# First attention of a fused transformer kernel: weights loaded as rows and turned on TensorE, two key chunks written in place, mask fills on VectorE and GpSimd

**Profile.** The page is one execution under the profiler, slowest core; times in us unless marked ns, Lnnn a source line. Parts: engine busy times, 40 slices in busy tenths (PEclk is TensorE's granted clock), DMA queues, the critical chain, the costliest instruction groups (busy, mean ns, idle before and its releaser), DMA issues. The chain is left out here.

```text
span 657.1 us, 15436 instructions; the slowest of 8 cores (652.4 to 657.1 us)
## 1 busy us (share of the span) xinstructions
PE 605.0 (92%) x5582; PEld 359.3 (55%) x5582; DVE 454.6 (69%) x1084; ACT 457.5 (70%) x1302; POOL 292.8 (45%) x437
## 2 busy tenths in 40 slices
PE   5679999999999969689999999999999999999877
PEld 3334322452222336256777777677777777777635
DVE  3378999889888763576776667675766676676355
ACT  2279999899999955365666767575666676776434
POOL 2102214233545500246465655657667667644224
PEclk9599999999999999989999999999999999999979
DMA  6225830000000000100000001000000000000000
GB/s 110 83 63 125 265 86 18 1 2 2 1 1 1 1 1 1 37 1 1 2 1 1 2 1 34 1 2 1 1 2 1 22 21 1 2 2 1 1 1 17
DMA packets 25729, 15.21 MB, mean 23 GB/s; under 512 B 14387, under 2 KB 23477, under 8 KB 25526
## 3 DMA queue, kind: packets, MB, share of 16 engines
q1 hardware_dynamic: 25654, 14.22, 8.6%
HBM read 10.67 MB, written 0.26 MB: 17 GB/s over the span
## 5 line engine op out<-in xcount | busy, mean ns | idle before, releaser
L791 ACT ACTIVATE a_e<-a_score,a_neg_max 128x256 f32<-128x256 f32 (+1 forms) x416 | 189.8, 617 | 17.6 <-DVE a_neg_max L886 17.5
L1677 DVE TENSOR_SCALAR_CACHE_REDUCE a_e<-a_score,mask_fill 128x577 f32<-128x577 f32 (+1 forms) x128 | 131.7, 1048 | 46.6 <-PE a_score L1460 46.6
L886 DVE TENSOR_REDUCE a_neg_max<-a_score 128x2 f32<-128x512 f32 (+1 forms) x208 | 136.9, 683 | 35.4 <-PE a_score L688 34.2
L1621 POOL TENSOR_SCALAR a_e<-a_e,a_recip 128x1601 f32<-128x1601 f32 x64 | 102.0, 1604 | 125.2 <-DVE a_recip L1689 125.2
L791 ACT ACTIVATION_READ_ACCUMULATOR a_e<-a_score,a_neg_max 128x1 f32 (+1 forms) x416 | 132.0, 351 | 0.0
L1524 ACT ACTIVATE a_eT<-a_bank 128x512 f32<-128x512 f32 (+1 forms) x160 | 77.6, 534 | 43.9 <-PE a_bank L1425 43.8
L1531 ACT ACTIVATE a_e<-a_e,a_least 128x1601 f32<-128x1601 f32 x64 | 103.6, 1622 | 1.6 <-DVE a_least L1684 1.6
L1425 PE MATMUL a_bank<-ident,a_e 128*128 128x128 f32 (+1 forms) x832 | 99.4, 276 | 2.8 <-POOL a_e L1621 2.8
L1437 PE MATMUL a_bank<-a_eT,v 128*64 128x128 f32 (+1 forms) x1664 | 98.0, 275 | 0.7 <-DVE a_eT L1653 0.7
L1437 PEld LDWEIGHTS a_bank<-a_eT,v 128*64 128x64 f32 (+1 forms) x1664 | 90.2, 137 | 13.8 <-issue 12.7
L1425 PEld LDWEIGHTS a_bank<-ident,a_e 128*128 128x128 f32 (+1 forms) x832 | 89.6, 140 | 7.1 <-issue 3.1
(11 more groups left out here) (219 smaller groups left out, 662.7 us busy)
## 6 DMA issues: line engine op xcount, KB each, us to landing
a_k_op<-a_k_parts SPq DMA_DIRECT2D x28, 100.1 KB, 2.2
a_mask_i<-in_mask_BxSxS_ik SPq DMA_DIRECT2D x2, 1089.0 KB, 9.3
a_mask_i<-in_mask_BxSxS_ik SPq DMA_DIRECT2D x2, 512.0 KB, 7.6
a_ctx_rows<-in_ctx SPq DMA_DIRECT2D x2, 512.0 KB
a_wkv_in<-in_L_xattn_Wkv SPq DMA_DIRECT2D x1, 1024.0 KB
a_ctx_rows<-in_ctx SPq DMA_DIRECT2D x2, 256.0 KB, 3.1
a_wq_in<-in_L_xattn_Wq SPq DMA_DIRECT2D x1, 512.0 KB
a_w_e_in<-in_L_ffn_ew SPq DMA_DIRECT2D x1, 512.0 KB
```

The source lines that it names most:

```text
L791: ex = nc.scalar.activation(e[n % SLOTS][0:r, i, :], score[w % SCORES][0:r, i % 2, :], ACT.Exp, bias=neg_max[n % SLOTS][0:r, i:i + 1], acc ...
L886: nc.vector.tensor_reduce(neg_max[n % SLOTS][0:r, w % 2 * 2:w % 2 * 2 + 2], score[w % SCORES][0:r, :, :], AX.X, ALU.max, negate=True).then ...
L1621: nc.gpsimd.tensor_scalar(x, x, recip[u % SLOTS][:, 0:1], 1.0, ALU.mult, ALU.mult).then_inc(s_norm, 1)
L1677: nc.vector.tensor_scalar(e[u % SLOTS][:, w], taken(i, half), sh.mask_fill[:, b * QT + q:b * QT + q + 1], None, ALU.add, ALU.min, accum_ou ...
```

**Timings so far.**

| what | us |
|---|---|
| median of 3 executions | 658.63 |
| lowest, highest | 658.55, 659.26 |
| the profiled execution: its own time | 658.92 |
| the profiled execution: span of its slowest core | 657.1 |
| spans of its cores | 652.4 to 657.1 |
| busy, whole span: TensorE, VectorE, ScalarE, GpSimd | 605.0, 454.6, 457.5, 292.8 |

**Task.**

```python
Q = jnp.einsum('bsd,hdk->bhsk', query, Wq) + bq[None, :, None, :]
K = jnp.einsum('bsd,hdk->bhsk', key, Wk) + bk[None, :, None, :]
V = jnp.einsum('bsd,hdk->bhsk', value, Wv) + bv[None, :, None, :]
scores = jnp.einsum('bhqk,bhsk->bhqs', Q, K) * SCALE
scores = jnp.where(mask[:, None, :, :] == 0, MASK_FILL, scores)
soft = jax.nn.softmax(scores, axis=2)
out = jnp.einsum('bhqs,bhsv->bhqv', soft, V)
concat = out.transpose(0, 2, 1, 3).reshape(query.shape[0], query.shape[1], -1)
return concat @ Wo.T + bo
...
x = x + _L0_xattn_ref(_layernorm(x, axis=-1), ctx_1024, ctx_1024, mask_BxSxS2_ik1, ...)
x = x + _L0_ffn_ref(_layernorm(x, axis=-1), ...)
x = x + _L1_xattn_ref(_layernorm(x, axis=-1), ctx_1024, mask_BxS_ik0, ...)
x = x + _L1_ffn_ref(_layernorm(x, axis=-1), ...)
```

**Change tried.** The three weights are loaded as 16 rows of 1024 numbers, turned by eight transposes each on TensorE, and put in place by ScalarE (`turn_w`, `place_w`); group 0's keys and queries get their repeated weight columns straight from the turned weights (`repeat_group0`). The query and key biases are turned in one tile. The keys of chunks 0 and 1 of the first group are made by a matmul with repeated weights and written straight into the four bands (`kd`: the high part into all bands by ScalarE, then the low part into two bands by VectorE); the same chunks are made again later, in the old way, for the other groups. The mask of the first batch entry is loaded in three parts instead of two; VectorE fills chunk 0, GpSimd chunk 1 whole and chunks 2 and 3 in four pieces each, one after each unit. The first transposed mask goes through an unused score buffer and is copied by ScalarE. 22 small matmuls ahead of the first scores are left out. The side jobs stand at other units.

```diff
-    K0_PLACED = tuple((c,) for c in range(NC))
-    lead_in = [("ctxT", 0, 0), ("bias",), ("k", 0, 0), ("q", 0, 0), ("mask", 0, 0), ("ctxT", 0, 1)]
+    K0_DIRECT = (0, 1)
+    K0_PLACED = tuple((c,) for c in range(len(K0_DIRECT), NC))
+    lead_in = [("ctxT", 0, 0), ("kd", 0, 0), ("q", 0, 0), ("ctxT", 0, 1)]
     at = {u: [] for u in range(UNITS)}
 
     def place(job, b, u):
         at[b * U + u].append(job)
 
-    for u, job in ((0, ("k", 0, 1)), (1, ("mask", 0, 1)), (2, ("v", 0, 0)), (3, ("ctxT", 0, 2)), (4, ("v", 0, 1)),
-                   (5, ("k", 0, 2)), (6, ("mask", 0, 2)), (6, ("ctxT", 0, 3)), (7, ("k", 0, 3)), (8, ("q", 0, 1)),
-                   (9, ("v", 0, 2)), (10, ("mask", 0, 3)), (11, ("v", 0, 3))):
+    for u, job in ((0, ("kd", 0, 1)), (1, ("mask", 0, 1)), (2, ("v", 0, 0)), (2, ("ctxT", 0, 2)), (3, ("k", 0, 2)),
+                   (4, ("v", 0, 1)), (5, ("ctxT", 0, 3)), (5, ("k", 0, 0)), (6, ("mask", 0, 2)), (7, ("k", 0, 3)),
+                   (8, ("k", 0, 1)), (9, ("v", 0, 2)), (9, ("q", 0, 1)), (10, ("mask", 0, 3)), (11, ("v", 0, 3))):
...
+    def emptier(j):
+        return "act" if j[:2] == ("ctxT", 0) and j[2] else "kd" if j[0] == "kd" else "dve"
+    jobs = Jobs([(j, emptier(j)) for j in order], 2)
...
-    fill_at = {0: (0, 1), 3: (0, 2), 6: (0, 3)}
-    fill_at |= {NT + 17 + 2 * c: (1, c) for c in range(NC)}
+    FILL_PIECES = 4
+    pool_fills = [(0, 1, None)] + [(0, c, i) for c in range(2, NC) for i in range(FILL_PIECES)]
+    dve_fills = [(0, 0)] + [(1, c) for c in range(NC)]
+    pool_fill_at = {n: pool_fills[n + 1] for n in range(len(pool_fills) - 1)}
+    dve_fill_at = {NT + 17 + 2 * c: (1, c) for c in range(NC)}
...
+        bk_in = sb("bk_in", [1, P])
         bq_rows = sb("bq_rows", [G, CP, W])
-        bq_cols = sb("bq_cols", [P, G])
+        bk_rows = sb("bk_rows", [1, CP, W])
+        bias_cols = sb("bias_cols", [P, G + 2])
+        bq_cols, bk_rep, bk_col = bias_cols[:, 0:G], bias_cols[:, G:G + 1], bias_cols[:, G + 1:G + 2]
+        wk_rows = sb("wk_rows", [D, CP, W])
...
+        w_stage = [x[0:H, :, :].rearrange("h a b -> h (a b)") for x in e[2:5]]
+        mask_turned = score[SCORES - 1][:, :, :].rearrange("p h q -> p (h q)").bitcast(BF16)
+        bias_turned = score[3][:, :, :].rearrange("p h q -> p (h q)")[:, 0:G + 2]
...
+        w_turned = [x[:, :, :].rearrange("p h q -> p (h q)")[:, 0:P] for x in (*score[0:2], attn_acc)]
...
+            def load_w(i, w):
+                sp.dma_start(w_stage[i], w.rearrange("h d k -> h (d k)")).then_inc(s_w_in[i], 16)
             sp.dma_start(sh.resid[:, :, :], a["x"].rearrange("b (q p) d -> p (b q) d", p=P)).then_inc(s_x, 16)
+            load_w(1, Wk)
+            load_w(0, Wq)
             load_ctx(0)
-            with nc.allow_non_contiguous_dma(reason="narrow weights, once"):
-                sp.dma_start(w_in[:, 1, :, :], Wk.rearrange("h d k -> d h k")).then_inc(s_wk, 16)
-                sp.dma_start(w_in[:, 0, :, :], Wq.rearrange("h d k -> d h k")).then_inc(s_wq, 16)
-                sp.dma_start(bq_in[:, :], bq.rearrange("(g h) k -> g (h k)", g=G)).then_inc(s_b, 16)
-                sp.dma_start(bk_col[:, :], bk.rearrange("h (k o) -> (h k) o", o=1)).then_inc(s_b, 16)
+            load_w(2, Wv)
+            sp.dma_start(bq_in[:, :], bq.rearrange("(g h) k -> g (h k)", g=G)).then_inc(s_b, 16)
+            sp.dma_start(bk_in[:, :], bk.rearrange("(o h) k -> o (h k)", o=1)).then_inc(s_b, 16)
             load_mask(0, slice(0, BANK), s_mask_head)
             load_ctx_rest(0)
-            with nc.allow_non_contiguous_dma(reason="narrow weights, once"):
-                sp.dma_start(w_in[:, 2, :, :], Wv.rearrange("h d k -> d h k")).then_inc(s_wv, 16)
-                sp.dma_start(bv_all[:, :], bv.rearrange("(o h) k -> o (h k)", o=1).to_broadcast([P, P])).then_inc(s_wv, 16)
-            load_mask(0, slice(BANK, SK), s_mask)
+            load_mask(0, slice(BANK, 2 * BANK), s_mask_second)
+            sp.dma_start(bv_all[:, :], bv.rearrange("(o h) k -> o (h k)", o=1).to_broadcast([P, P])).then_inc(s_bv, 16)
+            load_mask(0, slice(2 * BANK, SK), s_mask)
...
+            wait_emptied(sp, ("k", 0, 1))
             for g in range(1, G):
...
+            def fill_piece(b, c, i):
+                s0, r = CH[c]
+                if i is not None:
+                    lo, hi = r * i // FILL_PIECES, r * (i + 1) // FILL_PIECES
+                    s0, r = s0 + lo, hi - lo
+                pool.wait_ge(*((s_mask_second, 16) if c == 1 else (s_mask, 16)))
+                nc.gpsimd.tensor_scalar(fill[:, :, s0:s0 + r], mask_i[:, :, s0:s0 + r], 0.0, MASK_FILL,
+                                        ALU.is_equal, ALU.mult).then_inc(s_fill["pool"], 1)
             pool.wait_ge(s_b, 32)
+            nc.gpsimd.tensor_scalar(bk_rows[:, :, :], bk_in[:, 0:W].unsqueeze(1).to_broadcast([1, CP, W]), 1.0, 1.0,
+                                    ALU.mult, ALU.mult).then_inc(s_b_rows, 1)
             nc.gpsimd.tensor_scalar(bq_rows[:, :, :], bq_in[:, :].unsqueeze(1).to_broadcast([G, CP, W]), 0.125, 1.0,
-                                    ALU.mult, ALU.mult).then_inc(s_bq, 1)
-            pool.wait_ge(s_wq, 16)
-            for g in range(G):
-                src = w_in[:, 0, g * HG:(g + 1) * HG, :].rearrange("d h k -> d (h k)")
-                nc.gpsimd.tensor_scalar(wq_rows[:, g, :, :], src.unsqueeze(1).to_broadcast([D, CP, W]), 0.125, 1.0,
-                                        ALU.mult, ALU.mult).then_inc(s_wq_rows, 1)
+                                    ALU.mult, ALU.mult).then_inc(s_b_rows, 1)
             for x in vn:
...
+            fill_piece(*pool_fills[0])
+            pool.wait_ge(s_w[0], 1)
+            for g in range(1, G):
+                src = w_in[:, 0, g * HG:(g + 1) * HG, :].rearrange("d h k -> d (h k)")
+                nc.gpsimd.tensor_scalar(wq_rows[:, g, :, :], src.unsqueeze(1).to_broadcast([D, CP, W]), 0.125, 1.0,
+                                        ALU.mult, ALU.mult).then_inc(s_wq_rows, 1)
             pool.wait_ge(s_zero, SLOTS)
             for n in range(UNITS):
                 b, u = divmod(n, U)
                 scaled_v(n)
+                if n in pool_fill_at:
+                    fill_piece(*pool_fill_at[n])
...
+                elif j[0] == "kd":
+                    _, b, c = j
+                    s0, r = CH[c]
+                    wait_emptied(pe, ("ctxT", b, c))
+                    pe.wait_ge(s_wk_first, 1)
+                    mm = nc.tensor.matmul(bk_[:, 0:r], wk_rows[:, :, :].rearrange("d c w -> d (c w)"),
+                                          ctxT[b][:, s0:s0 + r], start=True, stop=True)
...
+                if b == g == 0 and t in [4 * c for c in K0_DIRECT]:
+                    pe.wait_ge(s_kd, t // 4 + 1)
+                    wait_emptied(pe, ("kd", 0, t // 4))
+                elif b == g == 0 and t in [4 * chunks[0] for chunks in K0_PLACED]:
                     pe.wait_ge(s_k0[[4 * chunks[0] for chunks in K0_PLACED].index(t)], 16 * CP)
                 elif t == 0:
                     pe.wait_ge(s_k[g], 16 * CP * (b + 1 if g else 1))
                 if g == 0 and t % 4 == 0:
-                    wait_emptied(pe, ("mask", b, t // 4))
+                    wait_mask(pe, b, t // 4)
...
+            def turn_w(i):
+                pe.wait_ge(s_w_in[i], 16)
+                rows = w_stage[i].rearrange("h (d k) -> h k d", k=DK)
+                for k in range(DK):
+                    mm = nc.tensor.transpose(w_turned[i][:, k * H:(k + 1) * H], rows[:, k, :], sh.ident[0:H, 0:H])
+                mm.then_inc(s_w_turned[i], 1)
+            def turn_biases():
+                pe.wait_ge(s_b_rows, 2)
+                nc.tensor.transpose(bias_turned[:, 0:G], bq_rows[:, :, :].rearrange("g c w -> g (c w)"), sh.ident[0:G, 0:G])
+                nc.tensor.transpose(bias_turned[:, G:G + 1], bk_rows[:, :, :].rearrange("g c w -> g (c w)"),
+                                    sh.ident[0:1, 0:1])
+                nc.tensor.transpose(bias_turned[:, G + 1:G + 2], bk_in[:, :], sh.ident[0:1, 0:1]).then_inc(s_b_turned, 1)
+            turn_w(1)
+            turn_w(0)
             job(lead_in[0])
-            keep_warm(nc, attn_acc[:, 0, 0:P], sh.ident_bf[:, :], sh.ident_bf[:, :], 8)
+            turn_biases()
+            keep_warm(nc, attn_acc[:, 0, 0:P], sh.ident_bf[:, :], sh.ident_bf[:, :], 6)
             ln.tensor(pe)
-            for j in lead_in[1:]:
+            for j in lead_in[1:-1]:
                 job(j)
-            keep_warm(nc, attn_acc[:, 0, 0:P], sh.ident_bf[:, :], sh.ident_bf[:, :], 22)
+            wait_filled_in(pe, 0, 0)
+            for t in range(TB):
+                for q in range(QT):
+                    mm = nc.tensor.transpose(mask_turned[:, t * SQ + q * P:t * SQ + (q + 1) * P],
+                                             fill[:, q, t * P:(t + 1) * P], sh.ident_bf[:, :])
+            mm.then_inc(s_mask0, 1)
+            job(lead_in[-1])
+            for i in range(2):
```

(151 more changed lines are left out.)

1 line of the change is left out of this document (removed).

**After the run.** The kernel needs nearly the same time, 0.29% less.

| | before | after |
|---|---|---|
| median, us (11 runs each) | 658.47 | 656.73 |
| ratio to before, 95% interval | 1 | 0.9971 (0.9960 to 0.9981) |
| span of the slowest core, profiled execution, us | 657.1 | 654.6 |
| spans of its cores, us | 652.4 to 657.1 | 648.9 to 654.6 |

The kernel became faster by 0.3%, not by the 1.9% that was forecast. 656.73 us lies outside the range of 640.5 to 651.0. Two of the 11 runs after, of 715 and 717 us, fell in a slower state, in which the cores of one die show a lower granted clock; the ratio is of the other runs.

What follows compares the result with a forecast made beforehand. The prediction took a chain of arrivals, not any engine, to limit the first attention's head. 658.6 us, less 11.5 for the head and 1 for the stretch behind, gave about 646 us; predicted 646.0, between 640.5 and 651.0.

Steps and rivals of the forecast that it cites:

- the stretch behind the head: First attention after its first score: paced by ScalarE and VectorE, -1 us net from fewer waits, added copies and removed fills.
- the added copies: Keys 0 and 1 made twice: about two more 0.69 us copies on ScalarE, the like on VectorE, against three 0.70 us fills.
- The warning on new waits: Stretch behind the head: new orders make new waits, for example for later groups' keys placed after chunk 1 is made again.
- The head: Start of the first attention: first score near 14 us instead of 25.51, -11.5 us.
- The biases: Head of the first attention: biases issued sooner, arriving near 6.5 us instead of 10.94 us.
- The mask's fill: Head of the first attention: first mask chunk filled by about 10.7 us; before, its fill began at 14.93 us.
- The queries' parts: Head of the first attention: queries' and keys' parts ready by about 12 us.
- the masking of the queries: Head of the first attention: masked queries come 1.84 us after the queries' parts.
- VectorE's two subtractions for the keys: Head of the first attention: two 32-row subtractions on VectorE end at about 13 us.
- GpSimd's room for the fills: From 30 to 60 us GpSimd is busy only 4.4 of 30 us, so it can take the mask fills.
- The later stages: Stages after the first attention: they keep their lengths and only start earlier.
- The strongest other side: Biases still near 11 us; layernorm queued behind them, GpSimd's fills and late group 1 keys stall TensorE: about 661 us; slower: 0.03.

**Why the prediction was wrong.**

**The main cause.** The first attention does start 9 us sooner, but its first head group, the 13 units that follow, takes 8.6 us longer (41.06 instead of 32.43 us on the slowest cores), so 0.43 us are left when the second group begins. The 8.6 us have two parts, told apart by the cores of one run and by an experiment in which all cores kept the clock:

- 3.6 us are TensorE's clock. Four of the eight cores were granted 0.50 of the clock (1.2 of 2.4 GHz) around 16 to 20 us and 27 to 33 us, after TensorE had stood idle for 2.3 us ahead of the first scores and again between side jobs; they took 41.0 to 41.1 us for the group. Three cores kept the full clock with the same instructions and gaps (2.5 us ahead of the context chunk on core 0) and took 37.4 us, ending at 649 instead of 654 us. What decided it on a core is open. The time is that of the slowest core, so the luckier cores did not count. With 76 idle matmuls put into TensorE's gaps all cores kept the clock and took 37.4 us, and the kernel took 655.15 us, 0.9942 of before (0.9927 to 0.9957) against 0.9971 for the change alone. The change also leaves out 22 idle matmuls ahead of the first scores; putting back these alone was not tried, but with them the kernel before was granted 0.50 through its first scores on every core.
- 5.0 us, at least, are in the order and number of side jobs: 37.4 us at full clock against 32.43 before. At least, because the group before ran its first 2.7 to 4.2 us at 0.50 (0.94 on average on the slowest core), and no run shows it at full clock. Against that core ScalarE is busy 1.9 us longer after (28.57 against 26.66, on a core at full clock) and idle 3.1 us longer. With the idle matmuls and without the second making of key chunks 0 and 1 the group took 34.7 instead of 37.4 us and the kernel 651.07 us, 0.9885 of before (0.9865 to 0.9905). The jobs left out had cost two waits for a PSUM bank that VectorE had yet to empty (1.49 and 0.72 us) and about 1 us of TensorE's matmuls each; 1.45 us came back as a wait for GpSimd's mask fill. How these 2.7 us divide between waits and work is open. With the same jobs and two of them moved by at most a unit, the group took 36.4 us, so 1.05 us hung on order alone. These two edits were not tried together, and what makes up the rest of the 5.0 us is open.

The Trainium skill, page "TensorE: Matmul & The Clock Gate", part 1 ("What's actually happening"), says that "the default state is throttled, and activity releases the throttle". The trace agrees on the four cores: 0.50 after the gaps, 1.00 on the same stretch once idle matmuls fill them; three cores kept 1.00 across the same gaps.

**The step that failed** was the term for the stretch behind the head, forecast at -1 us and measured at +8.6. It was worked out from busy times: ScalarE and VectorE had idle time there, the added copies were about as large as the fills taken away, so the stretch was to stay. But the idle time was not free capacity here, and TensorE's own work for the added jobs, about 1 us of matmuls for each key chunk, was not in the sum. TensorE, VectorE and ScalarE each meet the side jobs in one fixed order through two banks, and a job that needs the bank filled one unit earlier waits for the scores, maxima and emptying in between, and its own matmuls follow that wait: its unit takes 3.1 to 4.2 us instead of the 1.8 us of ScalarE's exponentials. The kernel before has two such steps in group 0 (3.56 and 3.52 us), the changed kernel five, with fifteen jobs where thirteen stood. The warning on new waits was there, but for the later groups' keys, which held nothing up (the step into the second group took 1.99 us before and after).

**The head** was right in kind, and too large by 2.4 us: the first score came at 16.45 us, against about 14 forecast and 25.51 before. The biases were near the estimate (their rows were written from 7.49 us against 6.5). The mask's fill began at 11.04 us, where it was to be done by 10.7. The queries' parts were there at 14.1 instead of 12 us, and the masking of the queries, with its 1.84 us as forecast, ended at 16.1. VectorE's two subtractions for the keys took 0.76 us each and ended at 15.65 instead of 13 us, and a context chunk that stands in front of the first scores in TensorE's queue waited 2.25 us for the bank which they free. Some of this looks like the clock again, though its column reads 1.00 on both cores there: the matmuls of the first keys and the first queries took 1.91 and 1.06 us on the slowest core, and 1.38 and 0.59 us on core 0, where the first score came at 15.11 us.

**GpSimd's room for the fills** was there, as forecast. A whole chunk takes it 3.66 us, but with the fills put back on VectorE the kernel took 661.39 us, 1.0041 of before (1.0026 to 1.0056), and the group 38.8 us on the core nearest to full clock, against 37.4. It holds only for this order: once the keys were not made twice, a fill on GpSimd was what TensorE waited for (1.61 us).

**The later stages** kept their lengths, as forecast: from the second group's first exponential to the end cores took 595.0 to 595.5 us after the change, and five of the eight 595.1 to 596.1 us before it. The other three took 597.2 to 597.5 us, the slowest among them: at the start of the last stage it was granted 0.50 to 0.53 from 632 to 638 us, the slowest core after the change 0.50 from 632 to 634 us and 0.96 by 634 to 636. With the idle matmuls and the change some cores had the long form too, so this is not put down to the change. It makes the 2.5 us between the profiled spans larger than the 0.43 us at the second group. How much of the measured 0.3% comes from it is open, and with it how much of the gain that was forecast is owed to the earlier start.

**The strongest other side** named in the forecast, late biases and stalls for about 661 us, did not come by its mechanism: the biases arrived in time, and the late keys held nothing up. The size of its stalls was near the truth, though: 8.6 of the 9.1 us that the head gained were lost again.

**What to carry to other kernels.**

A sum of busy times does not tell what a stretch can take up when several engines meet jobs in one fixed order: for each added job, ask which earlier job has to leave its buffer, and in which step the emptying engine reaches that one. Starting a pipeline sooner is worth only what its first steps keep, so put the first steps of both traces side by side before counting an earlier start as a gain. And look at every core's clock in a start-up phase: across the same gaps in TensorE's work some cores kept the clock here and some lost it, and the slowest one is the time.

**What the hardware showed.**

In one execution the same instructions ran at full clock on three cores and for two stretches at half clock on four, worth 3.6 us in 41; the eighth lost the clock in the first stretch alone (38.7 us). The first data came at slightly different times (VectorE's first statistics began at 3.97 to 4.59 us, earliest on a core that lost the clock).

The profile's column of the granted clock can read 1.00 where the matmuls say otherwise: with the side jobs in another order it reads 1.00 from 16 to 20 us on the slowest core, while matmuls of 128 x 512 in float16 took 0.63 us, as in the stretches that read 0.50, and 0.38 us where the clock was full. So read the durations beside the column.

A compare-and-scale from 32-bit integers to bfloat16 of 128 x 1024 took GpSimd 3.66 us and VectorE 0.69 us, and 1.07 us for 128 x 256 on GpSimd, while GpSimd's masking of 128 x 256 float16 queries took 0.46 us each. The Trainium skill, page "GPSIMD Engine Reference", section "4.1 Engine selection", calls one-input elementwise work on GpSimd "roughly line-rate", in a row on add, multiply and max that names no data types; this fill, 5.3 times as long as VectorE's, does not agree, and the measurement decides.
